# Reordering the first attention loop of a two-layer transformer kernel: mask by a matrix product, earlier value product, earlier turns

**Profiler page.** The page is one execution under the profiler, slowest core; times in us unless marked ns, Lnnn a source line. Parts: engine busy times, 40 slices in busy tenths (PEclk is TensorE's granted clock), DMA queues, the critical chain, the costliest instruction groups (busy, mean ns, idle before and its releaser), DMA issues.

```text
span 686.9 us, 13256 instructions
## 1 busy us (share of the span) xinstructions
PE 613.9 (89%) x5408; PEld 511.0 (74%) x5408; DVE 394.0 (57%) x735; ACT 329.3 (48%) x836; POOL 188.0 (27%) x194
## 2 busy tenths in 40 slices
PE   3689999999995879999959999999999998589997
PEld 2577877787774758888738788888888886368776
DVE  3678778777786546765483452442524517852463
ACT  2576667756674134433225554455444343265540
POOL 0664433244331122543042331112103003532000
PEclk9578999999996788999969999999999999789999
DMA  9440000000000353444100111102000002101013
GB/s 279 156 185 2 1 2 1 3 2 1 1 2 1 121 157 116 138 138 168 63 0 1 63 31 63 31 3 62 1 2 1 1 2 62 31 0 31 1 63 123
DMA packets 12605, 36.26 MB, mean 53 GB/s; under 512 B 2152, under 2 KB 3688, under 8 KB 11936
## 3 DMA queue, kind: packets, MB, share of 16 engines
q1 hardware_dynamic: 12304, 34.36, 15.5%
q10 hardware_dynamic: 240, 1.05, 0.6%
HBM read 34.29 MB, written 1.11 MB: 52 GB/s over the span
## 4 chain that ended last, share of the span: by engine, by line
PE 78%; ACT 8%; DVE 6%; issue 3%; DMA 2%; POOL 1%; SPq 0%; DVEq 0%; ACTq 0%
PE ps L1298 18%; PE ps L1300 17%; PE ps L1299 17%; PE ps L1413 9%; PE ps L1573 4%; PE ps L1370 2%; ACT raw_s L663 2%; PE ps L1724 2%; DMA xT<-in_x_T 2%; PE ps L1398 2%; ACT hid L621 1%; PE ps L1384 1%; ACT work L656 1%; PE ps L1561 1%; PE ps L1327 1%
## 5 line engine op out<-in xcount | busy, mean ns | idle before, releaser
L1165 DVE SCALAR_TENSOR_TENSOR strm_lo<-ps,col,strm_hi 128x512 fp32r<-128x512 f32 x32 | 24.0, 751 | 114.3 <-ACT strm_hi L779 113.2
L475 POOL TENSOR_TENSOR w_lo<-raw_w,w_hi 128x1024 fp32r<-128x1024 f32 x20 | 48.9, 2462 | 133.6 <-ACT w_hi L589 110.7
L1298 PE MATMUL ps<-act_hi,w_hi 128*128 128x512 f32 x160 | 65.4, 408 | 5.6 <-POOL act_lo L537 3.3
L1298 PE MATMUL ps<-w_hi,act_hi 128*128 128x512 f32 x160 | 66.0, 412 | 4.5 <-ACT junk L582 3.1
L1413 PE MATMUL ps<-raw_w,raw_s 128*128 128x256 f32 x256 | 63.4, 393 | 6.4 <-ACT raw_s L663 6.4
L763 ACT ACTIVATE work<-ps,col 128x512 f32<-128x512 f32 x64 | 44.2, 690 | 51.3 <-PE ps L1300 51.2
L1299 PE MATMUL ps<-act_lo,w_hi 128*128 128x512 f32 x160 | 64.2, 401 | 0.0
L1299 PE MATMUL ps<-w_lo,act_hi 128*128 128x512 f32 x160 | 64.0, 400 | 0.0
L1300 PE MATMUL ps<-act_hi,w_lo 128*128 128x512 f32 x160 | 64.0, 400 | 0.0
L1300 PE MATMUL ps<-w_hi,act_lo 128*128 128x512 f32 x160 | 63.7, 398 | 0.0
L1413 PEld LDWEIGHTS ps<-raw_w,raw_s 128*128 128x128 f32 x256 | 47.9, 197 | 15.4 <-ACT raw_s L663 9.7
(11 more groups left out here) (185 smaller groups left out, 1449.2 us busy)
## 6 DMA issues: line engine op xcount, KB each, us to landing
raw_w<-in_w_attn SPq DMA_DIRECT2D x16, 512.0 KB, 4.5
raw_s<-in_w_moe SPq DMA_DIRECT2D x11, 384.0 KB, 4.3
work<-comb_dram SPq DMA_DIRECT2D x10, 256.0 KB, 3.8
work<-comb_dram SPq DMA_DIRECT2D x18, 128.0 KB, 2.9
raw_w<-in_w_qkv SPq DMA_DIRECT2D x4, 512.0 KB, 12.6
raw_w<-in_w_o SPq DMA_DIRECT2D x1, 2048.0 KB, 7.8
raw_s<-in_w_ffn SPq DMA_DIRECT2D x8, 256.0 KB, 2.8
bd<-in_w_ada SPq DMA_DIRECT2D x1, 1536.0 KB, 6.6
```

What stands on the lines that cost most here:

```text
L475: G.tensor_tensor(flat(w_lo[:, slot]), raw, flat(f32(w_hi[:, slot])), ALU.subtract).then_inc(s_piece_lo, 1)
L1165: V.scalar_tensor_tensor(flat(strm_lo[:, n % SS]), ps[:, 4 + n % 2, :], c_("bv", 4 * (u // CHUNKS) + h), flat(f32(strm_hi[:, n % SS])), AL ...
L1298: mm(dst, ah, bh, start=start and i == 0, stop=False, **flags)
```

**Starting point.**

| | before |
|---|---|
| median of 3 runs | 683.33 us |
| profiled execution: its own time, span | 688.67 us, 686.9 us |
| TensorE (PE) busy | 613.9 us, 89% |
| VectorE (DVE) busy | 394.0 us, 57% |
| ScalarE (ACT) busy | 329.3 us, 48% |
| GpSimd (POOL) busy | 188.0 us, 27% |
| chain that ended last: PE, ACT, DVE | 78%, 8%, 6% |

**Task.**

```python
h = rmsnorm(hidden, attn_norm_w)
q = (h @ q_w.T).reshape(B, S, Hq, hd); k = ...; v = ...       # Hq 16, Hkv 4, hd 128, B 32, S 32, D 256
q = rmsnorm(q, q_norm_w); k = rmsnorm(k, k_norm_w)
# apply_rope: concatenate([x1 * c - x2 * s, x2 * c + x1 * s])
q = apply_rope(q, cos, sin); k = apply_rope(k, cos, sin)
scores = einsum('bhqd,bhkd->bhqk', q, repeat(k)) * scale
scores = where(causal, scores, finfo.min)
attn = einsum('bhqk,bhkd->bhqd', softmax(scores), repeat(v))
hidden = hidden + attn @ o_w.T
```

**Change tried.** The causal mask is no longer added by VectorE. TensorE writes it into the scores' bank first (identity times the mask, repeated for 16 heads), and the scores accumulate on it. The two half-width products of the rotary swap become one product over reversed halves. The value product moves from behind five groups of projections to behind four. ScalarE's exponential moves from behind the squares of the first group to ahead of them. The turns of q and k end two heads before the output projection does, and the turn of y stands between them, always in bank 3.

```diff
@@ ScalarE
             def take_proj(t, k):
 ...
                 A(raw[:, k, :], src, ACT.Copy).then_inc(s_raw_ready, 1)
+                if k == 0 and t >= 1:
+                    exp0(t - 1)
                 at = 4 * k
                 for h in range(4):
                     square(src[:, h * DH:(h + 1) * DH], DH, ssq[:, t % 2, at + h:at + h + 1])
@@ take_qkT
                     A(qkT[:, k * BANK:(k + 1) * BANK], ps[:, QK_BANK[k], :], ACT.Copy).then_inc(s_qkT_copied, 1)
+                    if k == 3 and t + 1 < TILES:
+                        take_y(t + 1)
+                if t + 1 < TILES:
+                    square_y(t + 1)
@@ the loop of ScalarE
                 if s < TILES:
                     take_proj(s, 0)
-                if s >= 1:
-                    act.wait_ge(s_s0_shifted, s)
-                    A(sm_e[:], sm_s[:], ACT.Exp).then_inc(s_e0, 1)
+                if s == TILES:
+                    exp0(s - 1)
 ...
-                if s < TILES - 1:
-                    take_y(s + 1)
@@ VectorE
+            V.tensor_copy(ident_r[:], ident).then_inc(s_mask_ready, 1)
+            V.tensor_copy(causal_r[:], k_("causal")).then_inc(s_mask_ready, 1)
@@ rope
+                    halves = "p h (x d) -> p h x d"
                     V.tensor_tensor(q4, s4, rep(tables[:, i, :], 4), ALU.mult)
-                    V.tensor_tensor(r4[:, :, 0:HD], s4[:, :, HD:DH], rep(tables[:, i + 1, 0:HD], 4), ALU.mult)
-                    link(V.tensor_tensor(r4[:, :, HD:DH], s4[:, :, 0:HD], rep(tables[:, i + 1, HD:DH], 4), ALU.mult))
+                    link(V.tensor_tensor(r4.rearrange(halves, x=2), s4.rearrange(halves, x=2)[:, :, ::-1, :],
+                                         rep(tables[:, i + 1, :], 4).rearrange(halves, x=2), ALU.mult))
                     V.tensor_tensor(q4, q4, r4, ALU.add).then_inc(s_roped, 1)
@@ softmax0_head
-                link(V.tensor_tensor(sm_s[:], sm_s[:], rep(k_("causal"), HQ), ALU.add))
                 link(V.tensor_reduce(sm_m[:], sm_s[:], AX_X, ALU.max))
@@ the loop of VectorE
+                if s < TILES - 1:
+                    y_lo(s + 1)
                 if s >= 1:
 ...
                     V.tensor_tensor(hid[:, s - 1, :], ps[:, 7, 0:D], hid[:, s - 1, :], ALU.add).then_inc(s_hid_attn, 1)
-                if s < TILES - 1:
-                    y_lo(s + 1)
@@ TensorE: turn_y (bank 3 in every step)
-                if t >= 2:
-                    pe.wait_ge(s_hid_attn, t - 1)
+                if t >= 1:
+                    pe.wait_ge(s_qkT_copied, QK * (t - 1) + 2)
@@ scores0
-                pe.wait_ge(s_qkT_copied, QK * (t + 1))
                 if t == 0:
                     pe.wait_ge(s_ada_ready, 1)
+                    pe.wait_ge(s_mask_ready, 2)
                 if t >= 1:
                     pe.wait_ge(s_s0_taken, t)
+                    pe.wait_ge(s_pv0_copied, BT * t)
+                mm(ps[:, 4, :].rearrange("p (h k) -> p h k", h=HQ), ident_r[:], rep(causal_r[:], HQ),
+                   start=True, stop=False, **flags)
+                pe.wait_ge(s_qkT_copied, QK * (t + 1))
 ...
-                                  qkT[:, k:k + SEQ], start=True, stop=True)
+                                  qkT[:, k:k + SEQ], start=False, stop=True, **flags)
@@ pv0
-                if t + 1 < TILES:
-                    pe.wait_ge(s_ylo, DK * (t + 2))
-                else:
+                if t >= 1:
                     pe.wait_ge(s_hid_attn, t)
@@ oproj
+            TURNS = ((0,), (1, 2), (3,), ())
 ...
                     if t + 1 < TILES and h % REP == REP - 1:
-                        turn_qk(t + 1, (h // REP,))
+                        turn_qk(t + 1, TURNS[h // REP])
+                        if h // REP == 2 and t + 2 < TILES:
+                            turn_y(t + 2)
+                    if t + 1 < TILES and h == HQ - 3:
+                        turn_qk(t + 1, (QK - 1,))
@@ the loop of TensorE
-                    proj(s, range(NPROJ - 1 if s >= 1 else NPROJ))
+                    proj(s, range(NPROJ - 2 if s >= 1 else NPROJ))
 ...
                     pv0(s - 1)
                     if s < TILES:
-                        proj(s, (NPROJ - 1,))
+                        proj(s, (NPROJ - 2, NPROJ - 1))
                     oproj(s - 1)
                 if s < TILES:
-                    turn_qk(s, range(QK) if s == 0 else (QK - 1,))
-                    if s < TILES - 1:
-                        turn_y(s + 1)
+                    if s == 0:
+                        turn_qk(0, range(QK - 1))
+                        turn_y(1)
+                        turn_qk(0, (QK - 1,))
                     scores0(s)
```

More of the change, by code:

```diff
@@ L103, in build_program @@
         half = sb("half", [P, HQ])
+        ident_r = sb("ident_r", [P, P], F32R)
+        causal_r = sb("causal_r", [P, SEQ], F32R)
         ssq = sb("ssq", [P, 2, HKV + HQ])
@@ L292, in build_program @@
         s_dve_chain = sem("dve_chain")
+        s_mask_ready = sem("mask_ready")
         s_conv_mm = sem("conv_mm")
@@ L364, in raw0 @@
             return raw_p[:, i, :] if i < RAWS else raw_x[:, i - RAWS, :]
-        def y_bank(t):
-            return 3 if t == 0 else 7
+        Y_BANK = 3
         def piece_free(i):
@@ L626, in take_y, with square_y, exp0 @@
                 for m in range(DK):
-                    A(act_hi[:, m, t * P:(t + 1) * P], ps[:, y_bank(t), m * P:(m + 1) * P], ACT.Copy,
+                    A(act_hi[:, m, t * P:(t + 1) * P], ps[:, Y_BANK, m * P:(m + 1) * P], ACT.Copy,
                       scale=c_("anw", m)).then_inc(s_yhi, 1)
+            def square_y(t):
                 square(hid[:, t, :], D, stat[:, t:t + 1])
+            def exp0(t):
+                act.wait_ge(s_s0_shifted, t + 1)
+                A(sm_e[:], sm_s[:], ACT.Exp).then_inc(s_e0, 1)
             def take_proj(t, k):
@@ L671, in _ @@
             take_y(0)
+            square_y(0)
             for i in range(3, NPROJ):
@@ L918, in y_lo @@
                 for m in range(DK):
-                    V.scalar_tensor_tensor(act_lo[:, m, s], ps[:, y_bank(t), m * P:(m + 1) * P], c_("anw", m),
+                    V.scalar_tensor_tensor(act_lo[:, m, s], ps[:, Y_BANK, m * P:(m + 1) * P], c_("anw", m),
                                            f32(act_hi[:, m, s]), ALU.mult, ALU.subtract).then_inc(s_ylo, 1)
@@ L1338, in turn_y @@
                 conv_taken(1 if t < Y_FIRST.stop else 2)
-                if t >= 2:
-                    pe.wait_ge(s_hid_attn, t - 1)
+                if t >= 1:
+                    pe.wait_ge(s_qkT_copied, QK * (t - 1) + 2)
                 for m in range(DK):
-                    last = nc.tensor.transpose(ps[:, y_bank(t), m * P:(m + 1) * P], hid[:, t, m * P:(m + 1) * P], ident)
+                    last = nc.tensor.transpose(ps[:, Y_BANK, m * P:(m + 1) * P], hid[:, t, m * P:(m + 1) * P], ident)
                 last.then_inc(s_ytok_T, 1)
```

**Outcome.** The kernel now needs 1.2% less time.

| | before | after |
|---|---|---|
| median, 7 runs each | 684.43 us | 677.84 us (675.66 to 680.53) |
| ratio, 95% interval | | 0.9881 [0.9847, 0.9915] |
| profiled execution, its span | 688.67, 686.9 us | 677.15, 675.3 us |
| steady step (scores to scores) | 21.73 us | 20.50 us |
| seven steps, first scores to eighth | 152.03 us | 143.54 us |

The change made the kernel 1.2% faster, 8.1 us by the ratio, 6.6 us by the medians. I had forecast 4.3 us and given faster by over 1% a chance of 0.11; 679.0 us lay near, and the range held the time, but the gain is nearer double the forecast.

The account below looks back on a forecast made before the run. TensorE was taken to bound the loop; 1.13 us of waits less 0.3 and 0.2 gave 0.6 us a step, 4.3 over seven, first and last steps nearly offsetting: 679.0 us, 8 times in 10 between 676.0 and 683.0.

Parts of the forecast that it names:

- The bound and the two waits: Steady step: TensorE bounds the loop, busy 20.59 of 21.72 us; two waits on ScalarE copies are all there is to gain, 7.9 us.
- The size of the waits: TensorE idles 0.61 us ahead of the output projection and 0.52 us ahead of the scores, 1.13 us a step.
- The second wait: TensorE's wait on ScalarE copies ahead of the scores, 0.52 us a step, covered by ending the q and k turns earlier.
- The mask product: One added 128x512 product for the mask on TensorE, an estimated cost of 0.3 us a step.
- The value product's wait for softmax: Behind four groups, the value product waits 0.1 to 0.3 us for the turned probabilities, as slack is removed.
- the sum: Per step 1.13 - 0.3 - 0.2 = 0.6 us gained, over seven steps 4.3 us.
- the row that I priced it by: Timeline before: probabilities turned at 130.12, about 129.4 without the mask's 0.69 us, against the fourth group's end at 129.32.
- The single swap: Rotary swap on VectorE: one 512-wide product for two overlapping ones of 0.42 us, a wash.
- The danger I named: Reversed halves cost VectorE twice as much: five ropes grow some 3 us a step, about 692 us; no separate chance given.
- First and last step: First step loses about 0.6 us, its last turn behind y's turn and copies; last gains about the mask's 0.7 us.

**Why the forecast had the right sign and range and half the size.**

**Main cause.** The kernel became faster because TensorE, which bounds the loop, no longer waits for ScalarE's copies. A steady step went from 21.73 to 20.50 us and TensorE is busy in all of it; seven steps gave 8.5 us, the ratio 0.9881 [0.9847, 0.9915] stands for 8.1 us.

**The bound and the two waits: right.** I took TensorE for the bound and two waits, ahead of the output projection and ahead of the scores, for all there was to gain. Putting the value product back behind five groups lengthened the step by 0.88 us, putting the turns back by 0.33 us; together they make 1.21 of the 1.23 us. (The forecast says that the value product moves two groups earlier; it moves one, from behind five groups to behind four, and two groups then cover its copies.)

**The size of the waits: the step that failed first.** It is 0.3 of the missing 0.6 us a step. I priced the waits by the idle times that the trace prints, 0.61 and 0.52 us. The first was worth 0.88: start to start the stretch was 1.00 us where the pace is 0.23, and the eight products behind it took 1.83 us instead of 1.72. A product here is drawn 0.39 us long while its successor starts 0.23 us later, so the idle time, counted from the drawn end, hides 0.16 us. The Trainium skill (Perfetto Trace Analysis, "Tensor Engine Instruction (MATMUL, LD_WEIGHTS)") says that the profiler estimates the end of a TensorE instruction instead of observing it; the trace fits that, since drawn ends reach 0.16 us past the next start. With the mask on VectorE and the value product behind four and a half groups it went to the extreme: the heads came 0.18 us late, 0.11 us of slow start came on top, and the trace printed no idle time at all. The second wait, 0.52 us by the print, was worth 0.33 + 0.24 = 0.57 us, where the 0.24 is the mask product that runs under it when the turns are put back. By starts it would be 0.69 (0.90 us from the turn of y to the scores, 121.45 to 122.35 before, less the pace of 0.21), so there the count by starts is 0.12 us too much; why stays open.

**The mask product: near.** I charged 0.3 us. Issued a second time it cost 0.22 us a step, and the stretch from the last heads to the scores is 0.24 us longer with it.

**The value product's wait for softmax: the second step that failed; it is absent.** I charged 0.1 to 0.3 us, 0.2 in the sum. After, the value product follows the fourth group by 0.32 us, as it followed the fifth before, with no wait. The cause is the row that I priced it by: it comes from the one step before in which VectorE began softmax 1.76 us behind the start of the scores; in the seven others it was 1.40 to 1.41, as it is after. (Why that one step was late, the trace doesn't show.) In a usual step before, the turned probabilities are ready 6.84 + 0.71 = 7.55 us behind the scores; without the mask's 0.72 us from start to start, and with the exponential free to follow at once, that makes 6.83, where the value product behind four groups can start at 6.90. After, they are ready at 5.98 + 0.71 = 6.69, since the exponential, ahead of the squares, starts 0.03 us behind the shift instead of 0.15. The slack is real but small, some 0.1 us: with the exponential behind the squares, 0.84 us later, the step grew by 0.77 us, and with the mask on VectorE the value product came 0.61 us later.

**So the sum**, per step: 0.88 + 0.57 - 0.24 = 1.21 us, measured 1.23, forecast 0.6. Against the forecast's terms the waits gave 0.32 us more, the mask took 0.06 less and the value product's wait took 0.2 less. Times seven this is 8.5 us, where I wrote 4.3.

**The single swap: right.** With two half-width products the step stayed at 20.50 us; the reversed product saves 0.07 us a rope on an engine with slack. The danger I named, that reversed halves cost double, didn't come up: the product over them took 0.69 us.

**First and last step: the signs right, the sizes within what the clock blurs.** From the first step's turns to its scores the time grew from 4.45 to 4.96 us, 0.5 of the 0.6 us that I charged (with the turns put back it was 4.61). In the last step the value product began 7.62 us behind the scores instead of 7.97, 0.35 us of the 0.7: the rest of the mask's time went into VectorE's wait for GpSimd ahead of the norms, which grew from 0.36 to 0.75 us. The whole last stretch gained 0.54 us in one pair of profiles and lost 0.39 in another, with the second profile of after (granted clock 0.74 there, against 0.77 and, before, 0.72), so its gain isn't shown.

**The parts don't add.** The mask's move gave nothing on the kernel before (21.73 us with it and without it), and taken back from the kernel after it cost 0.38 us a step. One reason is that the value product, behind five groups, starts 0.7 us after the probabilities are ready (8.26 against 7.55 us behind the scores), so a shorter softmax buys nothing there. The other is that the exponential stands behind the squares: in a usual step before, the squares end as the shift does, and with the mask taken away alone the exponential still starts 4.41 us behind the scores, as before. After, putting the exponential back costs 0.77 us. The mask's move and the exponential's need each other (with either put back, the exponential starts at 4.3 to 4.4 us instead of 3.58), and together they buy softmax the time that the earlier value product takes away.

**No better version found.** The mask on VectorE with the value product behind four and a half groups made 20.53 us a step; two places for the turns 20.49 us; softmax ahead of the norms in the last step 0.9885 [0.9847, 0.9924] to the kernel before, against 0.9881 and 0.9871 for the change itself. None is to be told from the change.

**What to carry to other kernels.**

Price a wait of TensorE by the starts on both sides of it, less the pace of the same products elsewhere, and add the slow start behind it; the printed idle time was short by 0.27 of 0.88 us here, and was nil for a wait that cost 0.29. The count held to the hundredth for one wait and was 0.12 us too much for the other. Before a margin of a tenth is read from one step, look whether the other steps have it: the row that I took was 0.2 us off the rest. Work that fills such a wait was free here, as the mask product was in the old order, and its price appeared only when the wait was gone. When a chain is shortened and its consumer moved forward in one change, test each part on both kernels: a part that is worth nothing alone may carry the rest.

**What the runs showed of the hardware.**

The start of the span, up to the first scores, took 54.1 to 58.7 us in thirteen traces of kernels whose code there is nearly the same. The granted clock of the first 58 us went with it: 0.85 in three traces of 54.1 to 54.5 us, 0.74 to 0.76 in six of 57.2 to 58.7, and 0.79 in the rest, of which three took 54.4 to 55.4 us and one 57.2. TensorE's 128x512 products there run at 0.43 us or 0.23 us from start to start, its two levels (1.2 and 2.4 GHz), and how soon the higher one comes differs between traces. In the last step, where TensorE idles for 3.5 us, for 1.3 to 2.0 and again for 2.2 us, the sixteen products of eight heads took 5.66 us in one profile of after (granted clock 0.65) and 6.66 in another (0.55); in a steady step (1.00) eight take 1.72. This sets how well one run can show a change of a few microseconds: single totals of the kernel after went from 675.66 to 680.53 us, while its steady step read 20.50 us in both traces.

A wait at the full clock cost more than its length: the first eight 128x256 products behind one took 1.83 us instead of 1.72, before, with the value product put back behind five groups, and with the mask on VectorE and the value product behind four and a half.
